# Another order for the token part and the middle part of a tower kernel on eight cores

## What was changed

In the token part, copies 1 and 2 of q and k and the identity are issued ahead of the single load of group 1. The six stacking transfers are issued three by the sync engine and three by ScalarE. The low part of k of group 1 is made on VectorE, between the two halves of `maxima(1)`, and the low parts of copy 2 on GpSimd. The quarter casts of the first weight chunk go to images 4 and 5. GpSimd sums two tiles of exponentials per image of group 1 and not three. In the middle part, several casts, absolute sums and squares change places in ScalarE's list, `w_low(7)`, `w_low(9)`, `invert_gamma(0)` and `take_out(0)` in VectorE's, and `total_gamma(0)`, `scores(1)` and the last piece of output 0 in TensorE's; the first gamma goes to another PSUM bank.

```diff
--- before.py
+++ after.py
@@ -54,7 +54,7 @@
 
 E_OVER_TERN = 2 * GB
 
-SUMMED = (NT, NT - 1)
+SUMMED = (NT, NT - 2)
 WSLOTS, WKEPT = 6, 3
 V_SLOT = WSLOTS - 1
 WCHUNK = KD * 512
@@ -84,7 +84,7 @@
 
 def dve_ring():
 
-    entries = [("scores", 0), ("gamma", 0), ("scores", 1), ("out", 0), ("out", 1)]
+    entries = [("scores", 0), ("scores", 1), ("out", 0), ("out", 1)]
     return {e: n for n, e in enumerate(entries)}
 
 
@@ -195,7 +195,7 @@
         ACTB = [bank(f"act_ring{i}") for i in range(ACT_BANKS)]
         OUT, DEN = bank("tok_out"), bank("tok_den")
         V1_BANK, X2_BANK = DEN, [ACTB[0], DEN]
-        DVEB = {("scores", 0): OUT, ("gamma", 0): OUT, ("scores", 1): OUT, ("out", 0): DEN, ("out", 1): OUT}
+        DVEB = {("scores", 0): OUT, ("scores", 1): OUT, ("out", 0): DEN, ("out", 1): OUT}
 
         tok_out, tok_den = [OUT, PB[3]], [DEN, PB[2]]
 
@@ -290,8 +290,6 @@
                 sp.wait_ge(qk_high, 1)
                 put(sp, 1, 0, high)
                 put(sp, 2, 1, high)
-                sp.wait_ge(q_low, 1)
-                put(sp, 2, 0, raw)
                 sp.wait_ge(k_low, 1)
                 put(sp, 1, 1, raw)
 
@@ -307,9 +305,10 @@
 
             for b in range(GB):
                 sp.dma_start(thrice[:, b, :, :], thrice_in[b]).then_inc(thrice_loaded[b], DMA)
-                if b == 0:
+                if b == 1:
+                    sp.dma_start(ident[:, :], ident_in).then_inc(ident_loaded, DMA)
+                if b == 2:
                     sp.dma_start(raw[:, :, :], qk_in).then_inc(qk_loaded, DMA)
-                    sp.dma_start(ident[:, :], ident_in).then_inc(ident_loaded, DMA)
             stack()
             load_w(0)
             for g in range(NG):
@@ -344,7 +343,6 @@
             def split_low():
                 pool.wait_ge(qk_high, 1)
                 nc.gpsimd.tensor_tensor(raw[:, 0, :].bitcast(F32R), raw[:, 0, :], high[:, 0, :], ALU.subtract).then_inc(q_low, 1)
-                nc.gpsimd.tensor_tensor(raw[:, 1, :].bitcast(F32R), raw[:, 1, :], high[:, 1, :], ALU.subtract).then_inc(k_low, 1)
 
             def lows_of(b):
 
@@ -398,15 +396,15 @@
                 nc.gpsimd.memset(QK[g][PARTS:CONTRACT, 1, :, :].bitcast(FP32), 1.0).then_inc(const_set, 1)
             pool.wait_ge(const_set, NG)
             lows_of(1)
+            lows_of(2)
             split_low()
-            pool.wait_ge(k_low, 1)
+            pool.wait_ge(q_low, 1)
             lows_of(3)
             pool.wait_ge(ones_set, 2)
             for m in range(M):
                 for i in range(1, SUMMED[m // GB]):
-                    if (m, i) == (M - 1, 2):
-                        inv_std(0)
                     sum_exps(m, i)
+            inv_std(0)
             w_low(2)
             inv_std(1)
             add_rope(0, 0)
@@ -437,6 +435,10 @@
                 act.wait_ge(both_full, bring[e] + 1)
                 return PB[bring[e] % NBANKS]
 
+            def round_parts(b):
+                act.wait_ge(thrice_loaded[b], DMA)
+                nc.scalar.copy(QK[0][0:PARTS, :, b, :], thrice[:, b, :, :]).then_inc(qk_rounded, 1)
+
             def take_max(m):
                 g, b = divmod(m, GB)
                 nc.scalar.copy(QK[g][PARTS:CONTRACT, 0, b, :], entry("max", m)[0:2, :]).then_inc(ring_read, 1)
@@ -527,30 +529,30 @@
                 nc.scalar.mul(gate_part(hh, s), gate_view(hid, s), HID_SHIFT).then_inc(hid_hi, 1)
 
 
-            for b in range(GB):
-                act.wait_ge(thrice_loaded[b], DMA)
-                if b == 0:
-                    nc.scalar.copy(QK[0][0:PARTS, 0, b, :], thrice[:, b, 0, :]).then_inc(qk_rounded, 1)
-
-                    act.wait_ge(qk_loaded, DMA)
-                    nc.scalar.copy(high[:, :, :].bitcast(F32R), raw[:, :, :]).then_inc(qk_high, 1)
-                    act.wait_ge(qk_high, 1)
-                    put(act, 0, 0, high)
-                    put(act, 0, 1, high)
-                else:
-                    nc.scalar.copy(QK[0][0:PARTS, :, b, :], thrice[:, b, :, :]).then_inc(qk_rounded, 1)
+            act.wait_ge(thrice_loaded[0], DMA)
+            nc.scalar.copy(QK[0][0:PARTS, 0, 0, :], thrice[:, 0, 0, :]).then_inc(qk_rounded, 1)
+            round_parts(1)
+            round_parts(2)
+            act.wait_ge(qk_loaded, DMA)
+            nc.scalar.copy(high[:, :, :].bitcast(F32R), raw[:, :, :]).then_inc(qk_high, 1)
+            act.wait_ge(qk_high, 1)
+            put(act, 0, 0, high)
             take_max(0)
+            put(act, 0, 1, high)
             for m in range(M):
                 for i in range(NT):
                     exps(m, i)
-                    if i == 2:
-
-                        if 2 <= m < M:
-                            w_high_quarter((m - 2) // KD, (m - 2) % KD)
-                        if m + 1 < M:
-                            take_max(m + 1)
-            w_high_quarter(1, 2)
-            w_high_quarter(1, 3)
+                    if (m, i) == (0, 0):
+                        round_parts(3)
+                    if (m, i) == (0, 1):
+                        act.wait_ge(q_low, 1)
+                        put(act, 2, 0, raw)
+                    if i in (1, 2) and m in (GB, GB + 1):
+
+                        w_high_quarter(0, 2 * (m - GB) + i - 1)
+                    if i == 2 and m + 1 < M:
+                        take_max(m + 1)
+            w_high(1)
             x_high(0)
             w_high(2)
             w_high(3)
@@ -572,12 +574,11 @@
             square(1, 2)
             take_turned(0, 3)
             take_turned(0, 4)
+            square(1, 3)
             w_high(7)
-            square(1, 3)
             take_turned(1, 0)
             take_turned(1, 1)
             abs_sum(0, 2)
-            abs_sum(0, 3)
             square(1, 4)
             exponentials(0)
             take_turned(1, 2)
@@ -588,9 +589,10 @@
                 context_high(0, b)
             take_v(1)
             take_turned(1, 4)
+            abs_sum(0, 3)
             w_high(9)
+            abs_sum(1, 0)
             first_step(0, 0)
-            abs_sum(1, 0)
             exponentials(1)
             abs_sum(1, 1)
             abs_sum(1, 2)
@@ -629,6 +631,11 @@
 
             def maxima(m):
                 for half in range(2):
+                    if (m, half) == (1, 1):
+
+                        dve.wait_ge(qk_high, 1)
+                        nc.vector.tensor_tensor(raw[:, 1, :].bitcast(F32R), raw[:, 1, :], high[:, 1, :], ALU.subtract
+                                                ).then_inc(k_low, 1)
                     dve.wait_ge(rows_full, 2 * m + half + 1)
                     for i in range(2):
                         ins = nc.vector.reduce_max(row_max[:, m, 2 * half + i:2 * half + i + 1], PB[2 * half + i][:, :], AX.X)
@@ -638,11 +645,13 @@
                 nc.vector.scalar_tensor_tensor(max_hl[:, m, :, 1], row_max[:, m, :], -1.0, max_hl[:, m, :, 0].bitcast(FP32),
                                                ALU.mult, ALU.subtract).then_inc(max_split, 1)
 
+            def take_den(g):
+                dve.wait_ge(totalled, g + 1)
+                nc.vector.transpose(den_t[:, :, :].rearrange("p k c -> p (k c)"), tok_den[g][:, :]).then_inc(den_read, 1)
+
             def finish_tokens(g):
 
-                dve.wait_ge(totalled, g + 1)
                 flat = den_t[:, :, :].rearrange("p k c -> p (k c)")
-                nc.vector.transpose(flat, tok_den[g][:, :]).then_inc(den_read, 1)
                 dve.wait_ge(den_read, g + 1)
                 link(nc.vector.reciprocal(rden[:, :], den_t[:, :, 0]))
                 link(nc.vector.transpose(flat, rden[:, :].unsqueeze(2).to_broadcast([P, HEADS, CH])))
@@ -712,13 +721,8 @@
                 return DVEB[e]
 
             def invert_gamma(w):
-                if w == 0:
-                    bank = entry("gamma", w)
-                    nc.vector.tensor_reduce(gamma[:, w:w + 1], bank[:, 0:FFN_CHUNKS], AX.X, ALU.add).then_inc(dring_read, 1)
-                    dve.wait_ge(dring_read, dring["gamma", w] + 1)
-                else:
-                    dve.wait_ge(gamma_full, w)
-                    link(nc.vector.tensor_reduce(gamma[:, w:w + 1], ACTB[1][:, 0:FFN_CHUNKS], AX.X, ALU.add))
+                dve.wait_ge(gamma_full, w + 1)
+                link(nc.vector.tensor_reduce(gamma[:, w:w + 1], ACTB[1][:, 0:FFN_CHUNKS], AX.X, ALU.add))
                 link(nc.vector.tensor_scalar(gamma[:, w:w + 1], gamma[:, w:w + 1], 1.0 / (FF * D), GAMMA_EPS, ALU.mult, ALU.add))
                 nc.vector.reciprocal(inv_gamma[:, w:w + 1], gamma[:, w:w + 1]).then_inc(inv_set, 1)
 
@@ -821,22 +825,20 @@
             nc.vector.tensor_tensor(*low_part(0, 0), ALU.subtract).then_inc(parts_done[0], 1)
             for m in range(M):
                 maxima(m)
-                if m == 0:
-
-                    dve.wait_ge(qk_rounded, 3)
-                    for of in range(2):
-                        nc.vector.tensor_tensor(*low_part(2, of), ALU.subtract).then_inc(parts_done[2], 1)
+
             w_low(0)
```

(38 more changed lines are left out.)

## The computation

```python
# x: (64, 96, 512); q, k, v are 32 channels each
weight = einsum('bct,bcs->bts', q * scale, k * scale)      # 512 x 512 per image
h = einsum('bts,bcs->bct', softmax(weight), v)             # (64, 32, 512)
h = h + attention(layernorm(h))     # 16 heads, 4 kv heads of 128; rms norm, rotary, causal, sequence 32
# bitlinear: w / mean(abs(w)) rounded and clipped to -1, 0, 1
n = layernorm(h)
h = h + bitlinear(sigmoid(bitlinear(n, w1)) * bitlinear(n, w2), w3)   # 512 -> 1408 -> 512
```

## The kernel as it stood

| | |
|---|---|
| time, median of 3 (lowest to highest) | 164.91 us (164.43 to 165.21) |
| the profiled execution: its own time | 165.06 us |
| its span on the slowest core, and on all eight | 163.3 us, 160.6 to 163.3 us |
| TensorE matmul, weight load | 140.6 us (86%), 97.2 us (60%) |
| VectorE, ScalarE, GpSimd | 117.1 us (72%), 101.9 us (62%), 81.9 us (50%) |
| granted TensorE clock | 0.99 to 1.0 on every core |
| DMA | 24.64 MB, mean 151 GB/s |
| chain that ended last, by engine | PE 49%, POOL 16%, DVE 13%, ACT 9%, DMA 6%, issue 5% |

### One profiled run, no edit

How to read it: one execution, slowest core, us unless ns; L and a number is a source line. 1 busy time by engine, 2 the same in 40 slices (tenths; PEclk the granted TensorE clock), 3 DMA queues, 4 the chain that set the end, 5 groups by cost and what they waited for, 6 DMA issues and landing times.

```text
span 163.3 us, 2701 instructions; the slowest of 8 cores (160.6 to 163.3 us)
## 1 busy us (share of the span) xinstructions
PE 140.6 (86%) x1010; PEld 97.2 (60%) x1010; DVE 117.1 (72%) x199; ACT 101.9 (62%) x207; POOL 81.9 (50%) x53
## 2 busy tenths in 40 slices
PE   0426899999989998999959975999899999999992
PEld 0204464444222575888838854688688799999440
DVE  0558877884968998969663999689597486888211
ACT  3435569986666945799929697929497934322100
POOL 8029999999585495999996369600010010000000
PEclk9999999999999999999999999599999999999999
DMA  5997999910025099999473997070534000000011
GB/s 156 231 230 170 161 329 316 307 50 6 0 32 225 0 287 265 297 387 322 183 257 114 283 268 304 4 257 0 193 86 177 0 0 4 4 0 4 0 64 64
DMA packets 5789, 24.64 MB, mean 151 GB/s; under 512 B 784, under 2 KB 912, under 8 KB 4112
## 3 DMA queue, kind: packets, MB, share of 16 engines
q1 hardware_dynamic: 5488, 23.94, 47.2%
q10 hardware_dynamic: 288, 0.52, 1.4%
HBM read 22.36 MB, written 0.52 MB: 140 GB/s over the span
## 4 chain that ended last, share of the span: by engine, by line
PE 49%; POOL 16%; DVE 13%; ACT 9%; DMA 6%; issue 5%; SPq 1%; DVEq 0%; POOLq 0%; ACTq 0%
POOL roped L382 7%; PE proj L1157 6%; PE proj L1156 6%; DMA qk_thrice<-in_qk_thrice 6%; PE act_ring L973 5%; PE proj L957 4%; ACT exps L446 3%; PE tok_den L1093 3%; PE act_ring L1168 3%; PE act_ring L1167 3%; POOL w_lo L373 3%; PE tok_out L983 2%; PE tok_out L1093 2%; PE tok_out L1099 2%; PE tok_den L1099 2%
## 5 line engine op out<-in xcount | busy, mean ns | idle before, releaser
L634 DVE TENSOR_REDUCE tok_den<-proj 128x1 f32<-128x512 f32 x32 | 20.5, 691 | 7.4 <-PE proj L957 7.3
L446 ACT ACTIVATE exps<-act_ring 128x512 f32<-128x512 f32 x32 | 18.5, 597 | 9.5 <-PE act_ring L973 9.0
L957 PE MATMUL proj<-qk_parts 96*128 96x512 f32 x32 | 13.1, 512 | 9.1 <-DVE qk_parts L821 6.3
L707 DVE TENSOR_TENSOR w_lo<-w_raw,w_hi 128x2048 fp32r<-128x2048 f32 x8 | 20.0, 2498 | 0.8 <-ACT w_hi L460 0.8
L1156 PE MATMUL proj<-x_hi,ternary 128*128 128x128 f16 x176 | 20.0, 219 | 0.0
L1157 PE MATMUL proj<-x_lo,ternary 128*128 128x128 f16 x176 | 20.0, 219 | 0.0
L368 POOL TENSOR_TENSOR rstd<-var,minus_half 128x1 f32<-128x1 f32 x4 | 4.8, 1190 | 27.7 <-DVE var L656 27.7
L1156 PEld LDWEIGHTS proj<-x_hi,ternary 128*128 128x128 f16 x176 | 17.3, 98 | 0.3 <-issue 0.3
L1157 PEld LDWEIGHTS proj<-x_lo,ternary 128*128 128x128 f16 x176 | 17.2, 98 | 0.0
L491 ACT ACTIVATE ternary<-ffn_raw 128x1024 f16<-128x1024 f32 (+2 forms) x12 | 16.7, 1397 | 0.0
L973 PE MATMUL act_ring<-qk_parts 98*128 98x512 f32 x32 | 15.5, 512 | 1.1 <-ACT exps L446 0.5
(11 more groups left out here) (142 smaller groups left out, 306.3 us busy)
## 6 DMA issues: line engine op xcount, KB each, us to landing
w_raw<-in_w_attn SPq DMA_DIRECT2D x10, 1024.0 KB, 6.9
ffn_raw<-in_w_ffn SPq DMA_DIRECT2D x3, 1024.0 KB, 10.7
ffn_raw<-in_w_ffn SPq DMA_DIRECT2D x6, 512.0 KB, 13.0
ffn_raw<-in_w_ffn SPq DMA_DIRECT2D x3, 768.0 KB, 12.6
qk_thrice<-in_qk_thrice SPq DMA_DIRECT2D x4, 384.0 KB, 8.5
qk_raw<-in_qk SPq DMA_DIRECT2D x1, 512.0 KB, 5.8
qk_parts<-qk_high SPq DMA_DIRECT2D x2, 256.0 KB, 6.7
qk_parts<-qk_high ACTq DMA_DIRECT2D x2, 256.0 KB, 6.8
```

Source lines behind the costliest of these rows:

```text
L446: nc.scalar.activation(exp_tile(m, i)[:, :], bank[:, :], ACT.Exp, scale=TOK_SCALE).then_inc(ring_read, 1)
L634: ins = nc.vector.reduce_max(row_max[:, m, 2 * half + i:2 * half + i + 1], PB[2 * half + i][:, :], AX.X)
L707: nc.vector.tensor_tensor(w_lo[s][:, :], w_raw[s][:, :], w_hi[s][:, :].bitcast(FP32), ALU.subtract).then_inc(w_split[j], 1)
L957: ins = nc.tensor.matmul(PB[t][:, :], QK[g][0:PARTS, 0, b, t * P:(t + 1) * P], QK[g][0:PARTS, 1, b, :], start=True, stop=True)
```

## Forecast, written ahead of the run

The kernel was taken as one chain that changes hands between engines and data waits. From 164.9 us, 3.7 (token part) and 3.5 (middle part) came off and 2.1 went back: 159.8 us, range 157.8 to 162.4.

## On the chip

Run time stayed within half a per cent, down by 0.44%.

The changed kernel took 164.14 us (median of 14 runs, 163.68 to 164.61); the kernel before took 164.79 us beside it (14 runs, 163.60 to 165.58). The ratio is 0.9956, 95% interval 0.9938 to 0.9974: 0.65 us won, of 5.1 us that were forecast. The time lies outside the stated range of 157.8 to 162.4 us.

A forecast was written before the change was run, and what follows sets the result against it.

The forecast's parts named there:

- The step that failed: Opening of the token part: q and k of group 1 taken up at about 10.8 us, with no cost for their stacking.
- the layer norm, the projections and their loads: After the token part's images: said to hang on the token part and move along with its 3.7 us gain.
- The second copy: Opening of the token part: second rounded copy (copy 1) taken up at about 6.2 us instead of 9.93.
- The first maximum: Opening of the token part: put down at about 12.6 us instead of 14.59, behind one cast and one issue; 2.0 us earlier.
- The second image: Token part: it no longer waits for late low parts; estimated gain 0.9 us.
- The strongest way to lose: ScalarE's low-part-of-q wait and two issues hold exponentials 2 us, weight loads do not follow, gates 3 us later: about 165.5 us.
- The quarter casts: Token part: two of six (0.61 us each) leave the exponential loop, two others fall where ScalarE idles; 0.8 us gained.
- The squares of (1, 3) ahead of the cast of chunk 7: Middle part: the cast ahead of these squares leaves the chain; 1.3 us gained.
- The low part of chunk 7 behind the context: Middle part: this VectorE work leaves its place between the last rotation and the context tops; 2.2 us gained.
- The last low product of output 0 in TensorE's way: Middle part: TensorE idles while the tops of group 1 are taken and runs this product (1.19 us) later; 0.9 us back.
- Output 0 taken later: Middle part: taken after chunk 9's and four context low parts, so norm and first gate inputs near TensorE's path; 1.2 us back.

## Afterwards

### Why the prediction was wrong

The forecast was 159.8 us, with 3.7 us won in the token part and 1.4 us net in the middle part. Measured were 4.5 us lost in the token part (169.39 us when made alone) and 4.7 us won in the middle part (160.16 us when made alone); together 164.14 us against 164.79.

**Main cause.** The token part turned a transfer that nobody had waited for into the wait that sets the time. Group 1's stacked q and k are filled by six transfers within the chip. With q and k loaded behind three copies, the first of the six starts at 12.9 us and not 8.1, and the last is issued by ScalarE at 16.30 us, 1.25 us after the first weight load. It lands at 29.4 us, and TensorE waits 4.25 us for it. With the weight loads held back until the stack had landed, and nothing else changed, the kernel took 161.13 us; with the last transfer issued ahead of the weights in the weights' own queue it took 160.76 us. The token part costs 4.0 us on top of the middle part (164.14 against 160.16), and 3.0 to 3.4 of them are this transfer sharing the DMA engines with the weights. From the first of the six to the first product of group 1 it is 16.4 to 17.2 us on the eight cores, and 13.4 to 13.6 with no weights in flight. The rest of the wait is the stack's own length from its late start: with no weights in flight it still landed at 26.7 us, 0.7 us after TensorE asked for it. Starting the first four at 8.3 us alone did not help (163.86 us), since the last one still stood behind the weights; that order also puts the first maximum 2.15 us later (15.71 us).

The Trainium skill's page "DMA: Bandwidth & Descriptors", section "Queues, rings and completion order", says that each DMA engine takes turns between the queues it has work for. By that rule a transfer in the second queue shares with all the weights in the first, and this trace agrees: in the kernel with the first four started at 8.3 us it took 11.4 us to land, against 3.9 us for one that stood just ahead of them. No run issues the last transfer from the second queue ahead of the weights, so what the queue counts for apart from the order stays open.

**The step that failed** is a term that the sum put at nothing. It took q and k of group 1 up some 4 us later than before (10.8 us against 6.99), let "the layer norm, the projections and their loads" move along with the first images, and gave no cost to the stack of group 1 being complete later, beside the weight loads. The runs showed a wait of 4.25 us in its place, and half the clock around it, for a token part that lost 4.5 us where 3.7 us were to be won. Up to image 3 the token forecast was right in kind and a little high. The second copy was to come at 6.2 us and came at 6.15. The first maximum was to come 2.0 us earlier and came 1.03 earlier, as q and k landed at 11.8 and not 10.8 us. The second image, freed of late low parts, was to give 0.9 us; between the first maximum and the third 1.30 us were gained. By image 3 the lead was 2.69 us. I asked what the later q and k do to ScalarE, not when the stack would then be complete and what would be in flight beside it. A count would have been a warning: six transfers of 256 KB are 1.57 MB, which at the 129 to 146 GB/s that the stack reached alone is 10.8 to 12.2 us of all DMA engines, an estimate, and TensorE asked 12.3 us after the first of them. The strongest way to lose that I named was ScalarE waiting for the low part of q; that wait did not appear. Its 165.5 us was also not fully priced: 159.8 with its 2 and 3 us is 164.8, and the weight loads that "do not follow" had no term of their own.

The fall of the clock belongs to the same cause. TensorE ran out of work at about 25 us; the granted clock fell to the lower level, 1.2 of 2.4 GHz, while it waited, and stayed there until 36 us (0.93 from 24 to 26 us, 0.50 from 26 to 34, 0.51 from 34 to 36, 1.00 from 36 on). From the start of group 1 to its first maximum it took 5.53 us so (29.39 to 34.92), and 4.34 us (26.73 to 31.07) in the profiled core of the kernel with the weights held back, where the clock stayed at 1.00: some 1.2 us. With the wait of 4.25 us that is 5.4 of the swing of 6.1 us between images 3 and 4; the rest was not split further. A shorter wait did not save the clock: with the last transfer ahead of the weights the profiled core waited 1.56 us and was still granted 0.50 from 26 to 32 us; with the weights held back the profiled core waited 0.72 us and kept 1.00.

**The other terms of the token part.** Between the last maximum and the high part of x the kernel before needs 8.0 us, the kernel after 9.0: TensorE has one more group of sums ahead of the turning of x, which was ready 1.4 us before TensorE took it, while the norm's last step got faster (0.55 us against 1.44). The quarter casts were to give 0.8 us; only one of them was to come ahead of the fourth maximum, the step to that maximum is 0.36 us shorter, and behind it they cannot be read. The token part had no lead left once the stack was late: with its last transfer mended, the whole change took 160.76 us, against 160.16 us with the middle part alone. These intervals overlap, so the new token order won nothing that can be measured even then. That is not the order with its stack in time: a wait of 1.56 us and the lower clock were still in it, and no run has the new order without them.

**The middle part**, point by point, from the two traces of the kernel before and of the kernel with the middle part alone. (1, 3) is group 1, chunk 3; output 0 is the output product of group 0; the tops are the high parts of the context.

- The squares of (1, 3) ahead of the cast of chunk 7: 1.3 us forecast; the stretch from the last rotation to the scores got 1.23 us shorter. That the two are so near is partly luck: the low part of chunk 6 (2.20 us) has moved into the same stretch, which nobody had in the sum.
- The low part of chunk 7 behind the context: 2.2 us forecast, 1.65 us measured. The next wait took over: in the kernel with the whole change, the tops end at 101.48 us and ScalarE's copy of v at 101.84.
- The last low product of output 0 in TensorE's way: 0.9 us back forecast, 0.90 us measured.
- Output 0 taken later: 1.2 us back forecast, none measured (the last step gained 0.12 us). TensorE's own products of output 1 covered the norm.
- Not in the sum: project(1, 2) ahead of chunk 6's low part, 2.06 us. GpSimd's rotation took 3.33 us beside that low part and 1.29 us without it, and it stood on the chain. I had read the row's place in the chain, but not why that rotation was 2 us longer than its neighbour of 1.29 us.
- Not in the sum: 1.27 us between the start of output 0 and the context of group 1. In the profiled core of the kernel before, TensorE waited 1.91 us for the context tops, and its clock was 0.82 from 100 to 104 us and 0.75 from 104 to 108; in the kernel with the middle part alone it stayed at 1.00. The first two groups of products behind the wait took 1.81 and 1.87 us there, and 1.20 and 1.01 here. Three of the eight cores before show this fall, so this is worth something only where such a core is the slowest, as the profiled one is.

On the rotation, the Trainium skill's page "SBUF — State Buffer", section "Who interferes with whom", says that a VectorE instruction with two SBUF inputs contends with a GpSimd instruction that reads SBUF. The trace agrees: 3.33 us beside the low part, 1.29 us where VectorE was idle at first and then multiplied out of PSUM.

Two large errors of opposite sign, 8.2 us too good for the token part and 3.3 us too little for the middle part, happen to leave a result that looks like a small change. From the time alone one would have said that the change did little.

### What to carry to other kernels

When a load is moved later, follow everything that is made from it to its last reader, with bytes and with what else is in flight by then; a transfer that has slack today is not free. Put a small transfer that someone will wait for ahead of the bulk loads (here it went into their own queue), not behind them in a second one. And when a row in the chain is much longer than its equals, ask what runs beside it: moving that neighbour can be worth as much as the rows one meant to remove (2.06 us here). A change of two parts is to be timed in its parts.

### What was unexpected in the hardware

- Six copies within the chip, each onto 32 partitions, keep all DMA engines busy (share 1.04 and 1.06) at only 129 and 146 GB/s, where the weight loads of the kernel before move 299 and 326 GB/s at a share of 0.95. By bytes they look cheap; by engine time a byte of them costs more than twice a byte of a weight load (299 to 326 against 129 to 146). No run shows why.
- In one kernel a transfer of 256 KB took 3.9 us just ahead of the weight loads, and another 11.4 us in the other queue just behind the first of them.
- A wait of 4.25 us on TensorE came with half the clock from 26 to 36 us, at a cost of about 1.2 us beyond the wait itself. A wait of 1.56 us in another kernel still came with half the clock for some 6 us, and one of 0.72 us with none.
